# Making each group of second-layer products with one VectorE instruction of 128x2560 instead of two of 128x1280

**Trace summary.** The page is one execution under the profiler, slowest core; times in us unless marked ns, Lnnn a source line. Parts: engine busy times, 40 slices in busy tenths (PEclk is TensorE's granted clock), DMA queues, the critical chain, the costliest instruction groups (busy, mean ns, idle before and its releaser), DMA issues.

```text
span 1600.2 us, 15402 instructions
## 1 busy us (share of the span) xinstructions
PE 1471.0 (92%) x4560; PEld 839.7 (52%) x4560; DVE 1428.4 (89%) x1097; ACT 485.8 (30%) x513; POOL 1013.5 (63%) x642
## 2 busy tenths in 40 slices
PE   0168999999999999999999999999999999999999
PEld 0024555565555555565555655555555655556555
DVE  0247999989999899999999899998999999998996
ACT  0012333333332333233332323333332332333232
POOL 7778888888888778685868868686786830000000
PEclk9989999999999999999999999999999999999999
DMA  3676778967777767776787676767777666775520
GB/s 96 128 160 158 187 174 200 232 138 175 168 170 167 187 169 163 170 166 152 175 188 190 145 169 164 174 162 180 173 166 178 150 162 159 184 191 143 118 59 0
DMA packets 112621, 255.68 MB, mean 160 GB/s; under 512 B 23667, under 2 KB 54108, under 8 KB 112566
## 3 DMA queue, kind: packets, MB, share of 16 engines
q1 hardware_dynamic: 92132, 249.68, 63.6%
q0 software_dynamic: 20416, 5.43, 3.8%
q10 hardware_dynamic: 18, 0.01, 0.0%
HBM read 236.40 MB, written 18.62 MB: 159 GB/s over the span
## 4 chain that ended last, share of the span: by engine, by line
PE 67%; DVE 18%; issue 8%; POOL 2%; DMA 2%; SPq 1%; ACT 0%; DVEq 0%; POOLq 0%; ACTq 0%
PE acc L762 39%; DVE prod L548 9%; PE acc L772 9%; PE acc L768 8%; PE acc L769 8%; DVE low L568 6%; POOL emb L370 2%; PE ps_m L796 2%; DMA shift_x<-x_dram 1%; DVE cur L614 1%; PE ps_m L788 1%; PE ps_m L786 1%; SPq L247 1%; DVE cur L619 1%; PE ps_m L803 0%
## 5 line engine op out<-in xcount | busy, mean ns | idle before, releaser
L370 POOL DMA_INDIRECT emb<-in_tbl,ids_now x624 | 1005.0, 1611 | 282.4 <-issue 187.2
L762 PE MATMUL acc<-prod,w_sb 128*128 128x512 f32 (+1 forms) x2056 | 941.7, 596 | 33.9 <-DVE prod L558 18.9
L548 DVE TENSOR_TENSOR prod<-tile_x,tile_h 128x1280 f32<-128x1280 f32 x512 | 739.0, 1490 | 59.9 <-PE acc L772 32.8
L485 ACT ACTIVATE high<-prod 128x1024 fp32r<-128x1024 f32 (+1 forms) x318 | 363.7, 1144 | 934.7 <-PE acc L772 673.6
L762 PEld LDWEIGHTS acc<-prod,w_sb 128*128 128x128 f32 (+1 forms) x2056 | 389.1, 190 | 406.4 <-issue 365.7
L568 DVE TENSOR_TENSOR low<-prod,high 128x1024 fp32r<-128x1024 f32 (+1 forms) x318 | 423.4, 1332 | 1.5 <-ACT high L485 1.5
L768 PE MATMUL acc<-high,w_high 128*128 128x512 f32 (+1 forms) x700 | 403.7, 577 | 0.0
L542 DVE TENSOR_TENSOR prod<-shift_x 117x1536 f32<-117x1536 f32 x127 | 256.8, 2023 | 30.6 <-PE acc L772 27.4
L769 PE MATMUL acc<-high,w_low 128*128 128x512 f32 (+1 forms) x700 | 275.7, 394 | 0.0
L772 PE MATMUL acc<-low,w_high 128*128 128x512 f32 (+1 forms) x700 | 221.7, 405 | 39.0 <-DVE low L568 38.3
L768 PEld LDWEIGHTS acc<-high,w_high 128*128 128x128 f32 (+1 forms) x700 | 132.1, 189 | 93.0 <-issue 71.5
(11 more groups left out here) (50 smaller groups left out, 208.0 us busy)
## 6 DMA issues: line engine op xcount, KB each, us to landing
tile_x<-x_dram SPq DMA_DIRECT2D x160, 512.0 KB, 9.3
shift_x<-x_dram SPq DMA_DIRECT2D x480, 156.0 KB
tile_h<-h_dram SPq DMA_DIRECT2D x128, 512.0 KB, 7.6
emb<-in_tbl,ids_now POOLq DMA_INDIRECT x624, 2.4
h_dram<-next_h SPq DMA_DIRECT2D x32, 256.0 KB, 4.9
x_dram<-emb_t SPq DMA_DIRECT2D x30, 256.0 KB, 2.5
x_dram<-emb_t SPq DMA_DIRECT2D x32, 56.0 KB, 2.1
w_sb<-in_w SPq DMA_DIRECT2D x1, 704.0 KB, 7.8
```

Of the source, the lines that this page charges most:

```text
L370: nc.gpsimd.indirect_dma_start(out=emb[:, p, f * DIM:(f + 1) * DIM], out_offset=None, in_=tables[f], in_offset=bass.IndirectOffsetOnAxis(a ...
L485: nc.scalar.activation(high[0:rows, part, 0:slab.split, :], prod[0:rows, slot, tiles, :], ACT.Copy).then_inc(high_made, 1)
L548: last = nc.vector.tensor_tensor(prod[:, slot, :, piece:piece + PIECE], tiles[:, :, cols], h[:, u:u + 1, cols].broadcast_to([PART, XT, PIE ...
L762: last = nc.tensor.matmul(acc, w, prod[0:rows, slot, c, :], start=slab.first and c == 0, stop=slab.last and not slab.split and c == many - 1)
```

**Starting point.**

| What | Value |
|---|---|
| median of three runs | 1601.9 us |
| the profiled execution, its span | 1602.04 us, 1600.2 us |
| TensorE matmul busy (PE) | 1471.0 us, 92% |
| VectorE busy (DVE) | 1428.4 us, 89% |
| ScalarE busy (ACT) | 485.8 us, 30% |
| GpSimd busy (POOL) | 1013.5 us, 63% |
| second-layer products, line 548 | 512 instructions, 739.0 us |
| TensorE matmuls of whole products, line 762 | 2056 records, 941.7 us |

**Task.**

```python
z0 = einsum('bid,bjd->bdij', e, e).reshape(B, 16, 39 * 39)
cur0 = relu(einsum('bdk,kl->bld', z0, W0))            # W0: (1521, 128)
next_h, direct0 = split(cur0, 2, axis=1)              # 64 channels each
z1 = einsum('bid,bjd->bdij', e, next_h).reshape(B, 16, 39 * 64)
cur1 = relu(einsum('bdk,kl->bld', z1, W1))            # W1: (2496, 128)
z = sum(concatenate([direct0, cur1], axis=1), axis=-1)
h = relu(concatenate([z, dense_ctx], axis=1) @ W_top1 + b_top1)
y = relu(h @ W_top2 + b_top2) @ W_top3
```

**Patch.** One constant goes from 256 to 512 columns. The loop over pieces in the second layer's branch of VectorE's `multiply` then runs once, and each instruction covers five tiles of 512 columns (2560 elements per partition) where it covered five of 256 (1280).

```diff
 BANK = 512
-PIECE = 256
+PIECE = 512
```

**Outcome.** Run time went up by 3.6%.

The changed kernel takes 1657.93 us (median of four runs, 1657.35 to 1661.24), against 1600.85 us for the kernel before in the same comparison. The ratio is 1.0359, 95% interval 1.0338 to 1.038: 57 us slower, where 6 us faster was forecast.

A forecast was written before the change was run, and what follows sets the result against it. The prediction took VectorE and TensorE to limit the steady part by turns; of 20 us saved on VectorE (256 groups, 0.08 us each), 6 us would reach the end, giving 1596.0 us, range 1590.0 to 1600.0 us.

The forecast's parts named there:

- The long instruction costs 2.82 us, 0.08 us less than two short ones.: VectorE's second-layer products: one instruction of 2560 takes about 2.82 us, two pieces of 1280 take 2.90 us.
- Of the 20 us that 256 slabs save at 0.08 us each, 4 to 7.5 us reach the end, 6 us likely.: Product groups on the chain: 50 to 94 at 0.08 us each save 4 to 7.5 us; 6 us taken.
- VectorE and TensorE limit the kernel by turns, and the old path, shortened a little, still bounds the end.: Steady part: chain is TensorE 67%, VectorE 18%, "issue" 8%; only VectorE stretches gain, at most 7.5 us.
- The way to a slower kernel is a product instruction of 2.98 us.: VectorE's product at 1.164 ns per element: 2.98 us, some 70 groups add 5.6 us, giving 1607.5 us; slower chance 0.04.

**Why the prediction was wrong.**

The cause of the 57 us is GpSimd's gathers. One instruction per field fetches embedding rows by row numbers in SBUF, and it is held while VectorE runs an instruction that reads both operands from SBUF. With one product instruction of 2.82 us per slab (the long instruction; a slab is a group of products over 512 columns) instead of two of 1.49 us (the short ones), the mean gather went from 1.611 to 2.013 us. The chain of the changed kernel lies 75% in the gathers, and TensorE's transposes wait 58.1 us for gathered rows. Shown by taking the load away: with 26 instead of 39 gathers in every block but the first, the kernel takes 1592.3 us with the long instruction and 1600.4 us with the short ones. It is not the transfers that became slower: the median from issue to landing is 2.4 us before and 2.3 us after.

Step by step:

- *The long instruction costs 2.82 us, 0.08 us less than two short ones.* Right: 2.821 us in the trace, and line 548's busy time fell by 18.4 us (739.0 less 720.6).
- *Of the 20 us that 256 slabs save at 0.08 us each, 4 to 7.5 us reach the end, 6 us likely.* Right in kind where gathers are light, and at the top of the range or a little above: 8.1 us between the two kernels with 26 gathers, whose runs each spread over 4 to 5 us. In their steady parts two blocks take 184.9 us instead of 186.1 us (between starts of TensorE's transposes of gathered rows, one set per block: 836.0 to 1020.9 us, and 840.2 to 1026.3 us).
- *VectorE and TensorE limit the kernel by turns, and the old path, shortened a little, still bounds the end.* This step failed. It took an engine's small share of the chain (GpSimd's was 2%) as leave to ignore it, and put what a longer VectorE instruction holds up at nothing without a reason. In its place GpSimd became the path: 76% of the chain, and 95 us of gathers per block where a block had taken 93 us. The page before had GpSimd at 1013.5 us busy, 63%, with gathers of 1.611 us on average, and between 700 and 752 us the timeline showed gathers of 0.94 to 3.04 us for the same work (and one of 12.03 us at 753.22 us).
- *The way to a slower kernel is a product instruction of 2.98 us.* It took 2.82 us; the slowdown came from another engine.

The sum that was missing can be made from the traces. A block needs 39 gathers, each with 0.30 us between it and the next. The gathers after 100 us have a mean of 1.69 us before (nine of 12 to 24 us included), so 39 x 1.99 = 78 us, below the 93 us of a block (186.1 / 2). After, the mean is 2.14 us, so 39 x 2.44 = 95 us: GpSimd sets the pace, and four blocks take 382.7 us (starts of transposes 498.9 to 881.6 us) where they took 372.2 us (470.4 to 842.6). The 2.14 us is known only from the trace after, and where GpSimd never waits, its gathers fill the block's time by themselves. But the trace before held a hint: a gather that started 0.07 us after a piece of 1.49 us took 2.23 us, to 0.81 us past its end. If one that starts 0.07 us after a product of 2.82 us ends as far past it, it takes some 3.56 us, an estimate from these numbers; after the change such gathers took 3.57 us.

Over the eleven steps from the fifth block's transposes to the last the steady part lost 28 us (409.4 to 1458.3 us against 380.0 to 1400.9 us).

The other large part lies at the start, where blocks follow each other faster and the gathers have no lead: the three steps from the second block's transposes to the fifth's take 82.1, 89.0 and 98.2 us instead of 69.0, 72.6 and 95.8 us, together 32 us. The two parts make 60 us beside a difference of 59.2 us in the spans (1659.4 less 1600.2). The part at the start came back too with 26 gathers in every block but the first (69.9 us for the first of these steps).

The trace of the changed kernel shows that the hold ends with a VectorE instruction, for 408 of the 429 held gathers with the first one to end clearly after their start; 415 of the 429 end 0.79 to 0.86 us after such an end. Nine gathers of the kernel before were held for 12 to 24 us, past several such ends, and why is open. That a shared read path is what holds them was not tested apart; two things fit it. The gathers that started beside a VectorE addition with one operand in PSUM took 0.94 to 0.95 us. And the Trainium skill, page "SBUF — State Buffer", section "Who interferes with whom", says that a VectorE instruction with two SBUF inputs contends with a GpSimd instruction that reads SBUF, and one with at most one SBUF input outside the two-port modes does not; this case's trace agrees, with 3.57 us and 0.94 us.

Length alone does not give the gathers' mean. Pieces of 1536 and 1024 elements gave 1.79 us and 1618.5 us for the kernel, worse than two of 1280, and four of 640 gave 1.598 us, no better. What counts is at how many ends of instructions a gather is ready. After a held gather the next one starts about 1.12 us (0.82 + 0.30) past the end that let it go. The pieces of 1280 end every 1.40 us, and one gather passed at each end. The piece of 1024 ends 1.13 us after the one of 1536, when the next gather has only just started and the next VectorE instruction has begun, and none passed there. The pieces of 640 end every 0.75 us, and one passed at every second end.

**What to carry to other kernels.**

Before joining VectorE instructions, look at what runs beside them on GpSimd: compare the same instruction's shortest and usual time, and line up its ends with VectorE's. An engine with little part in the chain still needs its rate worked out per block, with the time its instructions would have after the change. The join here saved 0.08 us of VectorE per slab, and a gather that started just after the product's begin took 3.57 us instead of 2.23 us; where two slabs of short instructions ran back to back four gathers passed (727.42 to 734.16 us), and beside two slabs of long ones two (767.15 to 773.76 us).

**What was not expected of the hardware.**

- An indirect gather that takes 0.94 us alone takes up to 3.57 us beside one product of 2.82 us, and ends about 0.82 us after it. VectorE's own instruction hardly pays for this: 2.808 to 2.861 us over all 256.
- The two engines fall into step: after a held gather, the next one starts 0.08 us after the next product (777.63 and 777.55 us) and is held for its whole length again.
- In the kernel before, eight gathers of 12.03 or 14.60 us, each the first after a wait for TensorE's transposes, were held past the ends of 7 to 9 VectorE instructions that followed each other without a gap. With 39 gathers and the long instruction GpSimd waited for no transpose, and there were none of these eight. The reason is open.
- Where TensorE waited for gathered rows, its granted clock was lower: 0.96 of full speed on average in the window from 200 to 600 us after the change, so partly at the lower of its two levels (1.2 of 2.4 GHz), and 1.00 in the same window before. TensorE's busy time rose by 9.9 us in all (1471.0 to 1480.9 us). What part of the 57 us the clock makes was not tried.
